# A six-sweep graph network on one core: normalised rows written straight into x, and beta times x added by VectorE from a transposed load

## The diff under test

Three things. In sweep 0, x comes a second time from DRAM, transposed on the host, with a row of beta broadcast over the partitions; GpSimd multiplies the two and VectorE adds the product to the PSUM sum as it evacuates it (`evacuate_first`), in place of the four identity matmuls and ScalarE's evacuation. The degree sums get one group of thin matmuls, with the second group's operand added into the first by VectorE (`whole_sums`), and are issued apart from the product with the layer's kernel (`degree_sums`). ScalarE writes the normalised rows into `x` itself, so `xn` and GpSimd's copies go; in sweep 4 the scaling and the residual become one operation for each block of 128, and `st5_lo` is made by VectorE.

```diff
 STAGES = {
-    "xb": (0, 3, 4, 5), "bx": (0,), "xw": (0, 3, 4), "at": range(6), "sq": (0,),
+    "xb": (0, 3, 4, 5), "bx": (0,), "at": range(6), "sq": (0,),
     "h1": (1, 2), "dinv0": (0,), "deg": (0,), "inv": (0,), "dg2": (0,), "t1": (0, 3, 4),
-    "resid": (0, 3, 4), "b3": (3,), "lb": (3,), "bst": (0, 3, 4), "agg": (0, 3, 4), "var": (0, 3, 4), "std": (0, 3, 4),
+    "resid": (0, 3), "b3": (3,), "lb": (3,), "bst": (0, 3, 4), "agg": (0, 3, 4), "var": (0, 3, 4), "std": (0, 3, 4),
     "rc": (0, 3, 4), "rstd": (0, 3, 4), "norm": (0, 3, 4), "xt": (0, 3), "ht": (5,), "uw": (0, 1, 2),
-    "vw": (3,), "xfin": (5,), "mm1": range(6), "rr": (0,), "mm2": (1, 2), "tx": (0, 3), "mu": (0, 3),
+    "vw": (3,), "xfin": (5,), "mm1": range(6), "rr": (0,), "rt": (0,), "md": (0,), "mm2": (1, 2), "tx": (0, 3), "mu": (0, 3),
 }
+
+
+def summed(s):
+
+    return "t1" if s == 4 else "resid"
...
+FIRST_END = [max(n for part in (SPLIT_AT, JOINT_AT) for (q, _), n in part.items() if q == c) for c in range(NC)]
...
-            xn = sb("xn", [P, CW], F32, swp)
             bx = sb("bx", [P, CW], F32, swp)
+            beta_b = sb("beta_b", [P, CW], F32, swp)
...
         def wait_row(eng, s, r):
 
-            if s > 0 and not ITEMS[s, r][-1].kept:
+            if s == 0:
+                eng.wait_ge(pe_tile, FIRST_END[r])
+            elif not ITEMS[s, r][-1].kept:
                 eng.wait_ge(pe_tile, ring_through(ITEMS[s, r][-1].seq))
...
             def load_late():
-                sp.wait_ge(pe_acc, NC)
+                wait_row(sp, 0, NC - 1)
...
+                    if s == 0 and n == NG - 3:
+                        if c > 0:
+                            sp.wait_ge(S["at"], done("at", 0, c) - 1)
+                        sp.dma_start(bx[:, :], xt_dram[c]).then_inc(xt_in, 16)
+                        sp.dma_start(beta_b[:, :], beta_rows[c].partition_broadcast(P)).then_inc(xt_in, 16)
...
                 if s == 5:
                     if first(c):
-                        pool.wait_ge(S["resid"], done("resid", 4, NC - 1))
+                        pool.wait_ge(S[summed(4)], done(summed(4), 4, NC - 1))
                     else:
                         pool.wait_ge(S["xfin"], done("xfin", 5, c) - 1)
                         pool.wait_ge(S["mm1"], done("mm1", 5, c) - 1)
-                    pool.wait_ge(S["xw"], done("xw", 4, NC - 1))
+                    pool.wait_ge(S["norm"], done("norm", 4, NC - 1))
                 else:
                     if not (s == 0 and first(c)):
-                        pool.wait_ge(S["resid"], done("resid", s, c) - 1)
-                        pool.wait_ge(S["xw"], done("xw", s, c) - 1)
+                        pool.wait_ge(S[summed(s)], done(summed(s), s, c) - 1)
+                    if s in (3, 4) and first(c):
+                        pool.wait_ge(S["norm"], done("norm", {3: 0, 4: 3}[s], NC - 1))
                 alone(pool)
...
-            def stationary5_lo(d):
-                pool.wait_ge(st5_hi_done, d + 1)
-                nc.gpsimd.tensor_tensor(cols(st5_lo, d), cols(x, d), cols(st5_hi, d).bitcast(F32),
-                                        ALU.subtract).then_inc(st5_lo_done, 1)
...
@@ -647,33 +656,16 @@
                                 pool.wait_ge(x_in[part], 16)
                         keep_old_x(0, c - 1)
                     if n == 5:
-                        if c > 0:
-                            pool.wait_ge(pe_acc, c)
-                            alone(pool)
-                        nc.gpsimd.tensor_tensor(blocks(bx[:, :]), blocks(cols(x, c)), spread(cols(beta, c, CB)),
-                                                ALU.mult).then_inc(S["bx"], 1)
-                    if n == 13 and c > 0:
-                        pool.wait_ge(S["norm"], done("norm", 0, c - 1))
-                        alone(pool)
-                        nc.gpsimd.tensor_copy(cols(x, c - 1), xn[:, :]).then_inc(S["xw"], 1)
+                        pool.wait_ge(xt_in, 32 * (c + 1))
+                        nc.gpsimd.tensor_tensor(bx[:, :], bx[:, :], beta_b[:, :], ALU.mult).then_inc(S["bx"], 1)
 
             def step(s, c, par):
                 if s == 0:
                     first_row(c)
                     return
                 ps, pc = before(s, c)
-                if s == S4 and not (isinstance(c, int) and c < 2):
-                    stationary5_lo(c - 2)
-                if s == S5 and first(c):
-                    stationary5_lo(NC - 2)
                 if ps in STAGES["xb"]:
                     keep_old_x(ps, pc)
-                if ps in STAGES["xw"]:
-                    pool.wait_ge(S["norm"], done("norm", ps, pc))
-                    alone(pool)
-                    nc.gpsimd.tensor_copy(cols(x, row(ps, pc)), xn[:, :]).then_inc(S["xw"], 1)
-                if s == S5 and first(c):
-                    stationary5_lo(NC - 1)
 
             chunks(pool, step)
...
             def stationary5_hi(d):
-                act.wait_ge(S["xw"], done("xw", 4, d))
+                act.wait_ge(S["norm"], done("norm", 4, d))
                 nc.scalar.activation(cols(st5_hi, d), cols(x, d), ACT.Copy).then_inc(st5_hi_done, 1)
 
             def evacuate(s, c, par):
-                if s in NARROW:
+                if s in FLAT:
                     return
-                if s == 0:
-                    act.wait_ge(pe_acc, c + 1)
-                else:
-                    act.wait_ge(pe_tile, tile_no(s, c, NG - 1) + 1)
-                if not (s == 0 and first(c)):
-                    act.wait_ge(S["mm1"], done("mm1", s, c) - 1)
+                act.wait_ge(pe_tile, tile_no(s, c, NG - 1) + 1)
+                act.wait_ge(S["mm1"], done("mm1", s, c) - 1)
                 nc.scalar.activation(at[:, :], acc[par][:, :], ACT.Copy).then_inc(S["at"], 1)
...
             def second(s, c):
                 if s == 0:
-                    act.wait_ge(S["mm1"], done("mm1", s, c))
+                    act.wait_ge(S["md"], done("md", s, c))
                     nc.scalar.activation(sq[:, :], e1[:, 0:CB], ACT.Sqrt).then_inc(S["sq"], 1)
...
                     act.wait_ge(S["rstd"], done("rstd", s, c))
-                    if not (s == 0 and first(c)):
-                        act.wait_ge(S["xw"], done("xw", s, c) - 1)
+                    here = cols(x, row(s, c))
                     for b in range(CB):
-                        i = nc.scalar.activation(block_of(xn, b), block_of(xs, b), ACT.Identity,
+                        i = nc.scalar.activation(block_of(here, b), block_of(xs, b), ACT.Identity,
                                                  bias=nmr[:, b:b + 1], scale=rstd[:, b:b + 1])
                     i.then_inc(S["norm"], 1)
...
 
                 dve.wait_ge(sum_done, sums_through(c, PLAIN[c][-1]))
                 if c > 0:
-                    dve.wait_ge(S["mm1"], done("mm1", 0, c) - 1)
+                    dve.wait_ge(S["md"], done("md", 0, c) - 1)
                 nc.vector.tensor_tensor(row_folded, rsum[:, 0:CW], rsum[:, CW:2 * CW],
                                         ALU.add).then_inc(S["rr"], 1)
+
+            def evacuate_first(c):
+                wait_row(dve, 0, c)
+                if c > 0:
+                    dve.wait_ge(S["mm1"], done("mm1", 0, c) - 1)
+                dve.wait_ge(S["bx"], done("bx", 0, c))
+                nc.vector.tensor_tensor(at[:, :], acc[c % 2], bx[:, :], ALU.add).then_inc(S["at"], 1)
+
+            def whole_sums(c):
+
+                dve.wait_ge(S["rr"], done("rr", 0, c))
+                if not stored(0, c):
+                    dve.sem_inc(S["rt"], 1)
+                    return
+                dve.wait_ge(sums_done, stored(0, c))
+                nc.vector.scalar_tensor_tensor(out=row_folded, in0=sums[:, c, :], scalar=row_picker,
+                                               in1=row_folded, op0=ALU.mult, op1=ALU.add).then_inc(S["rt"], 1)
 
             def operand_lo(part):
                 dve.wait_ge(x_hi_done, part + 1)
...
                         remainder(c, n)
                     if n in PLAIN[c][1:]:
                         row_sum(c, PLAIN[c].index(n))
-                    if n == PLAIN[c][-1]:
+                    if n == max(PLAIN[c][-1], 7):
                         fold(c)
                     if c > 0:
-                        if n == 4:
+                        if n == 2:
+                            evacuate_first(c - 1)
+                        if n == 3:
+                            whole_sums(c - 1)
+                        if n == 5:
                             residual_1(0, c - 1)
-                        if n == 5:
                             residual_2(0, c - 1)
                         if n == 6:
                             statistics(0, c - 1)
...
                 dve.wait_ge(st_hi_done, ORDER[3].index(d) + 1)
                 nc.vector.tensor_tensor(cols(st_lo, d), cols(v, d), cols(st_hi, d).bitcast(F32),
                                         ALU.subtract).then_inc(st_lo_done, 1)
+
+            def stationary5_lo(d):
```

(63 more changed lines are left out.)

## The computation

```python
def _L0_gnn_ref(x, adj, kernel, bias, beta):
    inv_deg = 1.0 / (jnp.sum(adj, axis=1) + beta)
    agg = adj @ x + beta[:, None] * x
    return inv_deg[:, None] * agg @ kernel + bias
...
x = _layernorm(x + _L0_gnn_ref(x, adj, ...), axis=-1)
# L1: h = relu(adj @ (h @ W) + b) three times, then relu(h + x)
x = _layernorm(x + _L1_gnn_ref(x, adj, ...), axis=-1)
# L2: d = sum(adj, axis=1); (adj / sqrt(d_i) / sqrt(d_j)) @ (x @ W + b)
x = _layernorm(x + _L2_gnn_ref(x, adj, ...), axis=-1)
# L3: adj @ x + gamma * (softmax((x W_l) (x W_r)^T) x) W_h W_g
x = _layernorm(x + _L3_gnn_ref(x, adj, ...), axis=-1)
```

## Where the time went without the edit

| what | value |
|---|---|
| median of 3 runs | 1320.92 us (1320.33 to 1321.06) |
| profiled execution, its own time | 1323.62 us |
| profiled execution, span in the trace | 1321.8 us |
| TensorE matmul busy | 1266.1 us (96%) |
| VectorE busy | 969.1 us (73%) |
| ScalarE busy | 800.6 us (61%) |
| GpSimd busy | 268.5 us (20%) |
| DMA moved | 294.34 MB |

### One profiled run, no edit

The page is one execution under the profiler, slowest core; times in us unless marked ns, Lnnn a source line. Parts: engine busy times, 40 slices in busy tenths (PEclk is TensorE's granted clock), DMA queues, the critical chain, the costliest instruction groups (busy, mean ns, idle before and its releaser), DMA issues.

```text
span 1321.8 us, 17914 instructions
## 1 busy us (share of the span) xinstructions
PE 1266.1 (96%) x6139; PEld 831.9 (63%) x6139; DVE 969.1 (73%) x1242; ACT 800.6 (61%) x966; POOL 268.5 (20%) x175
## 2 busy tenths in 40 slices
PE   8999999989999899999999999998999999999987
PEld 3566666643332334787877888886676777767764
DVE  7998987620000556999999898877888888778885
ACT  1334556511110224787878777766978787788795
POOL 0211111000000110021112000005333343354355
PEclk9999999889999899999999999999999999999998
DMA  9978766589999699899999999960000000000000
GB/s 366 321 260 311 264 253 248 176 327 346 365 346 409 249 384 383 303 375 356 363 374 345 363 357 386 359 249 0 1 0 0 1 0 1 1 18 14 1 1 32
DMA packets 82817, 294.34 MB, mean 223 GB/s; under 512 B 9658, under 2 KB 11322, under 8 KB 82746
## 3 DMA queue, kind: packets, MB, share of 16 engines
q1 hardware_dynamic: 80496, 292.59, 59.2%
q10 hardware_dynamic: 2250, 0.82, 0.2%
HBM read 291.27 MB, written 2.10 MB: 222 GB/s over the span
## 4 chain that ended last, share of the span: by engine, by line
PE 69%; DVE 12%; ACT 6%; issue 6%; DMA 5%; POOL 1%; DVEq 0%; POOLq 0%; ACTq 0%; SPq 0%
PE acc L1546 8%; PE acc L1612 6%; PE acc L1607 6%; PE acc L1608 6%; PE acc L1694 5%; DMA raw<-in_adj_s 5%; PE acc L1460 4%; PE acc L1452 3%; PE acc L1456 3%; PE acc L1453 3%; DVE peak L1225 3%; DVE t_lo L1173 2%; ACT ring L927 2%; PE rs L1469 2%; PE rs L1551 2%
## 5 line engine op out<-in xcount | busy, mean ns | idle before, releaser
L1173 DVE TENSOR_TENSOR t_lo<-raw,t_hi 128x1024 fp32r<-128x1024 f32 x256 | 311.0, 1259 | 26.6 <-ACT t_hi L872 21.8
L872 ACT ACTIVATE t_hi<-raw 128x1024 fp32r<-128x1024 f32 x256 | 261.6, 1055 | 40.5 <-PE acc L1612 39.5
L1607 PE MATMUL acc<-t_hi,st_hi 128*128 128x512 f32 x512 | 201.9, 394 | 0.8 <-ACT t_hi L872 0.8
L704 POOL TENSOR_TENSOR ring_lo<-ring,p_hi 128x1024 fp32r<-128x1024 f32 x64 | 155.5, 2429 | 219.4 <-ACT p_hi L921 219.3
L1608 PE MATMUL acc<-t_hi,st_lo 128*128 128x512 f32 x512 | 199.5, 390 | 0.0
L1612 PE MATMUL acc<-t_lo,st_hi 128*128 128x512 f32 x512 | 159.5, 393 | 5.8 <-DVE t_lo L1173 5.1
L1247 DVE TENSOR_TENSOR ring<-ring,e 128x1024 f32<-128x1024 f32 x128 | 153.9, 1210 | 0.1
L915 ACT ACTIVATE ring<-ring 128x1024 f32<-128x1024 f32 x128 | 134.2, 1054 | 26.0 <-DVE ring L1247 25.8
L1694 PE MATMUL acc<-ring,x 128*128 128x512 f32 x256 | 120.4, 592 | 0.0
L1612 PEld LDWEIGHTS acc<-t_lo,st_hi 128*128 128x128 f32 x512 | 95.0, 188 | 30.6 <-DVE t_lo L1173 11.4
L1607 PEld LDWEIGHTS acc<-t_hi,st_hi 128*128 128x128 f32 x512 | 96.1, 188 | 21.8 <-DVE st_lo L1033 1.2
(11 more groups left out here) (231 smaller groups left out, 2240.1 us busy)
## 6 DMA issues: line engine op xcount, KB each, us to landing
raw<-in_adj_s SPq DMA_DIRECT2D x518, 512.0 KB, 5.7
kept_t<-in_adj_s SPq DMA_DIRECT2D x8, 512.0 KB, 7.2
x<-in_x SPq DMA_DIRECT2D x4, 512.0 KB, 8.9
kept_l<-in_adj_s SPq DMA_DIRECT2D x4, 512.0 KB, 7.5
kept_s<-in_adj_s SPq DMA_DIRECT2D x4, 512.0 KB, 6.6
kept_v<-in_adj_s SPq DMA_DIRECT2D x4, 512.0 KB, 6.6
kept_e<-in_adj_s SPq DMA_DIRECT2D x4, 512.0 KB, 8.6
kept_late<-in_adj_s SPq DMA_DIRECT2D x4, 512.0 KB, 11.4
```

The costliest lines, as they stand in the source:

```text
L704: nc.gpsimd.tensor_tensor(ring_lo[:, n % RING, :], slot(n), p_hi[:, m % 2, :].bitcast(F32), ALU.subtract).then_inc(pl_done, 1)
L872: nc.scalar.activation(t_hi[:, g % HL, :], raw[:, k, :], ACT.Copy).then_inc(hi_done, 1)
L1173: nc.vector.tensor_tensor(t_lo[:, k, :], raw[:, slot_no(s, c, g), :], t_hi[:, k, :].bitcast(F32), ALU.subtract).then_inc(lo_done, 1)
L1607: mm(a[:, :], block_of(st_h, b), hi[:, m], start=(g == 0 and j == 0), stop=False)
```

## Expected

TensorE was taken to set the pace in sweep 0, VectorE close behind and limiting early rows; some 5 us over four rows, 7.5 over three, about 1 each for first row and handover, made -13: 1308 us, range 1301 to 1317.

## Timing with the edit

The edit cost 0.93% of the run time.

The changed kernel takes 1332.74 us against 1320.99 us: a ratio of 1.0093, 95% interval 1.0077 to 1.0109. It is slower by 11.8 us. The profiled execution's span grew from 1321.8 to 1331.6 us.

The account below looks back on a forecast made before the run.

Parts of the forecast that it names:

- a little less: Sweep 0: unsized deduction from the gain, for VectorE and TensorE now waiting for each other at fixed tile numbers.
- Its strongest rival: Every row: TensorE's epilogue waits for saturated VectorE's evacuation, costing more than 2.5 us freed; about 1325 us; slower given 0.07.
- What was removed from TensorE: Sweep 0: identity matmuls 9.2 us and second group of degree sums 10.1 us; 19.3 us, about 2.5 a row.
- VectorE's new work: Sweep 0: eight evacuations and seven additions of sums at 0.69 us each add 10.4 us, 1.4 a row.
- That VectorE takes over in the early rows: Early rows of sweep 0: VectorE would need 32.4 us, TensorE 31.1; each row gains only about 1.2 us.
- The gain of sweep 0: Some 5 us over four early rows, 7.5 over three later, about 1 each from first row and handover: -13.
- the four that were allowed for: Early rows of sweep 0 where VectorE limits the gain to about 1.2 us each, some 5 us together.
- That sweeps 4 and 5 hardly move: Sweeps 4 and 5: little change, as TensorE waited only 4.0 us for VectorE's remainders.
- The exchange of work on VectorE: Sweeps 4 and 5: 5.4 us of residual additions exchanged for about as much of low parts.
- The extra loads: Sweep 0: the extra 4 MB of loads fall where DMA has room, at 0.75 and 0.62 before.

## Review

### Why the prediction was wrong

The forecast was 1308 us, faster by 13; the kernel took 1332.7, slower by 11.8.

**The main cause.** The change issues the degree sums behind TensorE's tile 3, where they stood behind tile 1, and leaves ScalarE's square root of the degrees behind tile 4; VectorE's residual, which needs that root, moves only from tile 4 to 5. Both engines work through their instructions in order, so ScalarE waited 44.7 us in sweep 0 for the sums (before: 21.4) and made no high parts meanwhile; VectorE then lacked them, and TensorE waited 16.6 us for low parts (before: 0.9). Moving the sums and their addition back to where they were, with no work changed, took the kernel to 1311.3 us, 0.9931 of the kernel before; leaving them late and moving what waits for them one or two tiles later gave 1310.9 us. The kernel before with its degree sums issued late took 1338.8 us where it takes 1319.2 without, a ratio of 1.0147; there VectorE stopped 40.5 us at the root itself (before: 15.9). So the place of the sums, against that of what waits for them, costs 20 to 22 us. The Trainium skill, "PSUM — Partial Sum Buffer", section "Engine vs sequencer instructions", says that the queues of ScalarE, VectorE and GpSimd are strictly first in, first out; the trace agrees: with a high part next in line, ScalarE was idle for 5.57 us before a square root of 0.17 us.

**The step that failed.** The prediction added up work row by row and put the effect of the order at "a little less", for VectorE and TensorE waiting for each other at fixed tile numbers. It never asked which instruction waits for the moved degree sums. The rows that could have told were at hand: ScalarE's square root already waited 21.4 us in sweep 0 before the change, so it was reached ahead of its input, and a delay of the sums would be passed on. What the prediction took for a small term was about 20 us. Its strongest rival, at about 1325 us, named VectorE's evacuation in program order as the danger. It had the sign and the kind of the loss, but the wrong instruction: with the evacuation put back alone and the sums left late, the kernel still took 1329.9 us.

**What was removed from TensorE** was over-sized. The prediction took the busy time of the removed matmuls, 19.3 us in sweep 0 or about 2.5 us a row. The records of neighbouring matmuls overlap: from one start to the next the identity matmuls held TensorE for 1.00 us, and both groups of sums for 1.70 us, where one group alone holds it for 0.81. That is 1.9 us a row, some 14 us in all (an estimate from one row). VectorE's new work was counted rightly: 10.7 us measured for 10.4 forecast, 686 ns for an evacuation and 746 for an addition with a multiplication.

**That VectorE takes over in the early rows** is seen in part once the order is put right: with the waiters late it is busy for 38.3 and 37.4 of 40 us in the windows from 80 to 160 us, but TensorE is almost full in the first of them too, with 39.5, and has time free only in the second, with 36.4. The gain of sweep 0 was over-sized. With the waiters late the first evacuation of sweep 1 came at 281.6 us, where it was 286.8 before; with the sums early at 283.0. That is 4 to 5 us, not the 13 forecast for sweep 0 and its handover. With 1.9 us a row in place of 2.5 the forecast's own sum loses about 2 of the 13; the rest I read as VectorE holding up more rows than the four that were allowed for, and that was not separated from the waits for high parts (14.6 us of idle VectorE were left).

**That sweeps 4 and 5 hardly move** was wrong the other way. From the first transposes of sweep 4 to the last of sweep 5 the kernel after took 339.1 us, before 345.1; with nothing of the change but the rows written straight into x and the new epilogue of sweeps 4 and 5 it was 339 as well. The exchange of work on VectorE was forecast as about equal and wasn't: scaling and residual fell only from 10.8 to 8.9 us, and 5.5 us of low parts came, 3.6 us more in all. But VectorE split a tile in 1231 ns, where it took 1261, some 7 us over 248 tiles, and TensorE's wait for low parts fell from 4.0 to 0.2 us. GpSimd's copies of rows and its low parts are gone there, which fits; no run separates it.

**How the parts add up.** By the medians, the rows written straight into x and the new epilogue of sweeps 4 and 5 gave 1.8 us, VectorE's evacuation from the transposed load 2.3, and its addition of sums 4.8, which makes the 8.9 us from 1320.2 to 1311.3; the first two are near the noise. The 1308 forecast and this 1311 are close by luck: too much was expected of sweep 0 and too little of sweeps 4 and 5.

**The extra loads** cost nothing that showed: the three kernels that have them and sums that hold up no waiter are the fastest of all, at 1311 to 1316 us, and in the changed kernel DMA was at 0.78 and 0.67 in the windows at 80 and 160 us.

**The clock** is not the main cause. In the changed kernel the granted clock was 0.91 on average from 160 to 240 us, where it was 1.00 and 0.99 before. That is two stretches of about 7 us at 1.2 GHz, from 191 and from 232 us, with the rest at 2.4 GHz, and each came just after TensorE had waited for a low part, 2.33 us up to 190.1 and 2.99 us up to 231.7. In the kernel with the waiters late it was 1.00 through both windows. Runs with about the same mean clock tell how much it matters: at 0.989 the changed kernel took 1332.0 us, the one with the waiters late 1310.9 and 1311.5, and at 0.988 the one with the sums early 1313.2; the kernel before at 0.989 took 1321.3 to 1323.0. So about 19 to 21 us of the cost of the place, and 9 to 11 us of the changed kernel's loss, remain at an equal clock. With its degree sums issued late the kernel before took 1336.0 us at 0.995 and, without the delay, 1316.1 and 1317.9 at the same clock.

### What to carry to other kernels

When a change moves an instruction later in one engine's order, find what waits for it on the others, and see whether that instruction was already waiting: then the delay is passed on, and everything behind it in the same queue waits too, however small the waiter is. Here an instruction of 0.17 us that stood ahead of TensorE's operands cost about 20 us; the same late sums with their waiters moved along cost nothing. Move the producer and its waiters together, and size what is removed from one start to the next, not by busy time. Only then is a sum of the work removed a forecast.

### What the runs showed of the hardware that was not expected

An addition by VectorE of 128x512 that took 0.69 us in the seven other rows of sweep 0 took 1.63 us while GpSimd multiplied two tensors of the same size (timeline of the kernel after, 149 to 168 us):

```profile
152.39 1.28 POOL L660 TENSOR_TENSOR bx<-bx,beta_b 128x512 f32<-128x512 f32 x1 [21.06 <-DMA beta_b<-in_beta_rows]
...
152.58 1.63 DVE L1112 TENSOR_TENSOR xs<-xs,xb 128x512 f32<-128x512 f32 x1
```

The Trainium skill, "SBUF — State Buffer", section "Who interferes with whom", says that a VectorE instruction with two inputs in SBUF contends with a GpSimd instruction that reads SBUF; these two lines agree. It was not the cause of the loss: without the transposed loads and this product, and with ScalarE's evacuation, the kernel still took 1329.9 us.
